# VectorE forms the last rows' low half ahead of the fourth chunk of the feed-forward output

## What was changed

In VectorE's order at the end of a pass, `low_x1` of the last chunk moves from behind `norm2(f, 3)` to directly behind `normalise1(b, C - 1)`. Only the 15 passes with both parts have another order by it. All instructions and all semaphores stay the same.

```diff
@@ -912,10 +912,9 @@
                     norm2(f, 2)
                 if att:
                     normalise1(b, C - 1)
+                    low_x1(b, C - 1)
                 if ffn:
                     norm2(f, 3)
-                if att:
-                    low_x1(b, C - 1)
 
             def first_weights():
 
```

## The computation

```python
q, k, v = proj(Wq), proj(Wk), proj(Wv)         # x is (16, 512, 256), 16 heads of 16
qf, kf = softplus(q) + 1e-6, softplus(k) + 1e-6
# for each token t, per head:
kv = kv + outer(kf_t, v_t);  z = z + kf_t
out_t = (qf_t @ kv) / (qf_t . z + 1e-6)
x = layernorm(x + out @ Wo.T)
h = concat([x, -x])
h = 2 * relu(s0 * h @ where(k0, 1, -1))         # 512 -> 1024
h = 2 * relu(s1 * h @ where(k1, 1, -1))         # 1024 -> 1024
h = s2 * h @ where(k2, 1, -1)                   # 1024 -> 256
x = layernorm(x + h)
```

## The kernel as it stood

| what | value |
|---|---|
| median of 3 runs | 1187.82 us |
| profiled execution / its span | 1187.84 us / 1186.0 us |
| mean granted clock of TensorE | 0.977 of full speed |
| PE busy | 1140.6 us (96%) |
| DVE busy | 781.9 us (66%) |
| ACT busy | 416.7 us (35%) |
| POOL busy | 198.6 us (17%) |
| chain that ended last | PE 87%, DVE 7%, DMA 4%, issue 1%, POOL 1% |
| L612 ACT high half of x1 (128x256), mean | 417 ns |
| x1t<-x1p transposing DMA, issue to landing, median | 2.6 us |

### Its profile

The page is one execution under the profiler, slowest core; times in us unless marked ns, Lnnn a source line. Parts: engine busy times, 40 slices in busy tenths (PEclk is TensorE's granted clock), DMA queues, the critical chain, the costliest instruction groups (busy, mean ns, idle before and its releaser), DMA issues.

```text
span 1186.0 us, 21760 instructions
## 1 busy us (share of the span) xinstructions
PE 1140.6 (96%) x7968; PEld 657.6 (55%) x7968; DVE 781.9 (66%) x1503; ACT 416.7 (35%) x785; POOL 198.6 (17%) x455
## 2 busy tenths in 40 slices
PE   5689999999999999999999999999999999999988
PEld 3345655555565565656556565555656556565544
DVE  5665757677575776757577575766757577575742
ACT  4333251613416142251614325152341614325132
POOL 2010210302122030211302121030211202021011
PEclk8589999999999999999999999999999999999989
DMA  5010200101011010100101010010100101010000
GB/s 157 14 24 18 55 18 22 49 4 49 18 36 35 13 43 19 49 18 22 49 13 40 18 40 31 19 52 4 49 18 25 46 13 40 18 53 0 9 27 18
DMA packets 62030, 36.84 MB, mean 31 GB/s; under 512 B 38592, under 2 KB 57920, under 8 KB 62016
## 3 DMA queue, kind: packets, MB, share of 16 engines
q1 hardware_dynamic: 62016, 36.66, 10.9%
HBM read 19.86 MB, written 8.39 MB: 24 GB/s over the span
## 4 chain that ended last, share of the span: by engine, by line
PE 87%; DVE 7%; DMA 4%; issue 1%; POOL 1%; ACT 0%; SPq 0%; POOLq 0%; DVEq 0%
PE ffn_ps L442 38%; PE s_ps L364 7%; PE ffn_ps L456 6%; PE att_ps L407 6%; PE att_ps L418 5%; PE ffn_ps L428 5%; PE s_ps L428 5%; PE att_ps L337 4%; PE s_ps L327 4%; DMA x1t<-x1p 3%; PE att_ps L401 2%; DVE st L774 2%; PE att_ps L388 2%; DVE y L815 1%; PE s_ps L347 1%
## 5 line engine op out<-in xcount | busy, mean ns | idle before, releaser
L442 PE MATMUL ffn_ps<-h,w 128*128 128x512 f16 x2048 | 475.3, 380 | 0.0
L442 PEld LDWEIGHTS ffn_ps<-h,w 128*128 128x128 f16 x2048 | 190.6, 98 | 239.5 <-issue 39.0
L630 ACT ACTIVATE h<-ffn_ps 128x512 f16<-128x512 f32 x192 | 112.8, 596 | 379.9 <-PE ffn_ps L442 373.8
L806 DVE SCALAR_TENSOR_TENSOR h<-ffn_ps,h 128x512 f16<-128x512 f32 x192 | 127.6, 677 | 130.6 <-ACT h L630 130.5
L752 DVE TENSOR_TENSOR s_sb<-s_ps,causal 128x512 f32<-128x512 f32 x256 | 167.2, 685 | 33.9 <-PE s_ps L364 28.9
L456 PE MATMUL ffn_ps<-w,h 128*128 128x256 f16 x1024 | 122.1, 273 | 0.0
L976 POOL TENSOR_TENSOR rs<-mv,consts 128x1 f32<-128x1 f32 x64 | 12.1, 189 | 629.8 <-DVE mv L778 629.8
L759 DVE RECIPROCAL den<-den 128x256 f32<-128x256 f32 x64 | 111.4, 1742 | 0.0
L456 PEld LDWEIGHTS ffn_ps<-w,h 128*128 128x128 f16 x1024 | 97.6, 98 | 22.9 <-issue 7.9
L364 PE MATMUL s_ps<-q_par,kf 32*128 32x256 f32 x1024 | 95.6, 444 | 11.7 <-DVE s_sb L752 8.0
L612 ACT ACTIVATE x1p<-x 128x256 f16<-128x256 f32 x64 | 26.7, 417 | 226.8 <-DVE x L792 226.8
(11 more groups left out here) (70 smaller groups left out, 1313.0 us busy)
## 6 DMA issues: line engine op xcount, KB each, us to landing
xt_sb<-x_t_dram SPq DMA_DIRECT2D x16, 512.0 KB, 3.5
x_sb<-x_dram SPq DMA_DIRECT2D x64, 128.0 KB, 2.0
out_dram<-y SPq DMA_DIRECT2D x64, 128.0 KB, 1.9
h<-k_dram SPq DMA_DIRECT2D x1, 1024.0 KB, 9.4
x1t<-x1p SPq DMA_TRANSPOSE x64, 2.6
h<-k_dram SPq DMA_DIRECT2D x1, 512.0 KB, 6.8
wk<-wk_t_dram SPq DMA_DIRECT2D x1, 256.0 KB, 2.8
wq<-wq_t_dram SPq DMA_DIRECT2D x1, 256.0 KB, 4.6
```

The lines of the kernel that those rows point to most:

```text
L442: mm = pe.matmul(ps[:], w1[:, d, m * P:(m + 1) * P], h1[:, h, d, :], start=(d == 0 and h == 0), stop=(d == FT - 1 and h == 1))
L630: act.activation(to[:, 0, m, :], of, ACT.Relu).then_inc(high_ready.sem, 1)
L806: dve.scalar_tensor_tensor(out=to[:, 1, m, :], in0=of, scalar=0.0, in1=to[:, 0, m, :], op0=ALU.max, op1=ALU.subtract).then_inc(low_ready.s ...
```

## Measured

New time over old: 1.0043, so close to no change.

| | before | with the change |
|---|---|---|
| median | 1186.81 us (1186.17 to 1188.64, 6 runs) | 1192.59 us (1191.01 to 1193.24, 6 runs) |
| ratio, 95% interval | 1 | 1.0043 (1.0032 to 1.0054) |
| profiled execution / span | 1187.84 / 1186.0 us | 1192.67 / 1190.9 us |
| mean granted clock of TensorE | 0.977 | 0.980 |

The kernel is 5.8 us slower; the forecast was 7.8 us slower, at 1195.6 us in a range of 1190.0 to 1199.5.

The account below looks back on a forecast made before the run. TensorE was taken to bound the loop (87% of the chain). 14 passes losing 0.6 us, 8.4 us, less 0.6 us kept at the last hand-over, gave 7.8 us slower: 1195.6 us, range 1190.0 to 1199.5.

Parts of the forecast that it names:

- The transpose goes out 0.6 us earlier: Start of the feed-forward input layer: last rows' transpose issued 0.6 us earlier; TensorE starts at 640.66 instead of 641.26.
- The fourth chunk's sum starts 0.9 us later: VectorE's sum at 638.1 instead of 637.17, delaying GpSimd's statistics, ScalarE's last normalisation and the next first exponential; low half near 653.0.
- ScalarE and VectorE alternate with hardly a gap: From first exponential to clamps: the fourth low half of the first hidden layer ends near 653.0 instead of 652.10.
- The slack at the eighth tile: Between the fourth low half freeing its PSUM bank and TensorE's eighth hidden tile at 652.47: 0.2 to 0.37 us.
- A pass is 0.6 us longer: Eighth tile starts 0.9 - 0.3 = 0.6 us later, early start only waited away; 14 passes hand on 8.4 us.
- The way to the other side: ScalarE and VectorE chain absorbs 0.9 us before the eighth tile; 15 times 0.6 us gained, about 1178.9 us; faster 0.12.

## Looking back

### Why the prediction was right, and which terms were mis-sized

The main cause. The kernel got 5.8 us slower (1186.81 to 1192.59 us) because VectorE's sum and statistics of the fourth chunk start 0.85 us later. ScalarE's last normalisation follows them, and the next pass's first exponential stands behind it in the same queue. The chain of exponential, logarithm, features and low halves starts 0.76 us late by that, and the eighth hidden tile, which needs the PSUM bank that the fourth low half frees, waits 0.88 us in each of 14 passes. Of the 0.76 us, 0.31 are taken up by slack there, so a pass grows by 0.45 us, from 70.71 to 71.16, although its transpose goes out 0.60 us earlier. With the change in place and only that normalisation moved behind the second logarithm, the wait fell to 0.19 us and the kernel took 1183.6 us. With only TensorE's second value projection moved ahead of the eighth tile, the chain stayed 0.76 us late, but nothing waited for it, and the kernel took 1176.78 us.

1. The transpose goes out 0.6 us earlier and TensorE takes it, inside its 0.70 us of idle: right. The first hidden tile came 0.60 us earlier after the start of the key projection (3.69 against 4.29 us), and the wait for the transpose was gone in 14 hand-overs. The mean of about 0.77 us that was read for 15 of the 16 waits mixed two kinds: 1.79 us in the first, which the change does not touch, and 0.69 to 0.70 in the 14 that it does.

2. The fourth chunk's sum starts 0.9 us later and all of it reaches the fourth low half, by way of the last normalisation and the first exponential: the right path, too large a term. The sum came 0.85 us late, and ScalarE's normalisation and exponential 0.76 us. The 0.09 us between them were gained on GpSimd, whose work from its first operation to ScalarE's start took 638.47 to 639.70, 1.23 us, before, and 642.61 to 643.75, 1.14 us, after. The forecast had taken GpSimd's time as fixed.

3. From the exponential on, ScalarE and VectorE alternate with hardly a gap, so the delay arrives whole at the fourth low half: right. Exponential and low half were both 0.76 us late (4.00 against 3.24, and 15.89 against 15.13 us).

4. The slack at the eighth tile is about 0.3 us: right within its own range of 0.2 to 0.37. The low half ended 0.37 us ahead of the tile before the change and 0.06 us ahead of it after, so 0.31 us could be used.

5. A pass is 0.6 us longer: the term that was mis-sized. It is 0.76 - 0.31 = 0.45 us, and the traces have 71.16 against 70.71 us. The forecast was 0.9 - 0.3. Over the 15 hand-overs and the 14 late tiles the sum is 14 x (0.60 + 0.45) - 15 x 0.60 = 5.7 us, against the forecast of 7.8. Between the first hidden tiles of the first and of the last hand-over the two traces differ by (1142.15 - 75.76) - (1136.29 - 75.61) = 5.7 us.

6. The way to the other side, in which the chain absorbs the delay and only the gain of 0.6 us a pass is left: it did not come, but its size was right. With TensorE's second value projection moved ahead of the eighth tile, a pass took 70.10 us, 0.61 less than before. (15 times 0.6 us off 1187.82 is 1178.8; the forecast had 1178.9.)

7. What the forecast did not have: the last pass, 1 us shorter in the changed trace. From its first hidden tile to the end it took 1186.0 - 1136.29 = 49.7 us before and 1190.9 - 1142.15 = 48.8 after, which TensorE's clock accounts for (below). That is why the two profiled spans differ by 4.9 us and not 5.7.

8. That the sum of 5.7 us equals the 5.8 between the medians is in part luck, as the shorter last pass should leave 4.7. Times of one kernel spread by more than that 1 us, and its runs with a higher granted clock were the faster ones: of 23 of the kernel before, 12 with a mean granted clock of 0.977 took 1187.38 to 1190.13 us, and 4 with 0.981 took 1185.92 to 1186.71. The interval of the ratio, 1.0032 to 1.0054, allows 3.8 to 6.4 us. The stretch between the first hidden tiles of the first and the last hand-over leaves out both ends:

| kernel | that stretch, us | from there to the end, us |
|---|---|---|
| before | 1060.68 | 49.7 |
| with the change | 1066.39 | 48.8 |
| with the change, last normalisation behind the second logarithm | 1057.09 | 49.9 |
| with the change, value projection ahead of the eighth tile | 1051.73 | 48.8 |
| before, last normalisation behind the second logarithm | 1060.68 | 49.9 |
| low half between the fourth chunk's sum and statistics | 1059.21 | 48.7 |

Two alternatives fell, and a third reading was confirmed. VectorE's own queue did not make the loss: with its order as changed, the exponential was back at 3.26 us after the start of the key projection when only ScalarE's last normalisation was moved behind the second logarithm. It is not free of delay, though. The clamp that the exponential reads starts 0.61 us later with the change (2.53 against 1.92 us), hidden behind ScalarE's normalisation; with the normalisation out of the way the exponential starts at 3.26 us in VectorE's changed order and at 2.64 in the order before. Nor did ScalarE's order hide a gain of its own: the same move on the kernel before gave 1188.19 us against 1187.47, a ratio of 1.0 (0.999 to 1.0009), and the stretch of the table was the same to 0.01 us. And the loss follows the delay: with the low half between the sum and the statistics, the exponential was 0.24 us late instead of 0.76, the tile waited 0.36 us instead of 0.88, and the kernel took 1185.47 us.

The Trainium skill, "PSUM — Partial Sum Buffer", section "Engine vs sequencer instructions", calls the queues of ScalarE, VectorE and GpSimd strict first-in first-out. The traces agree: the exponential's input was ready at 643.48 (VectorE's clamp, 642.79 plus 0.69), but it started at 644.26, behind the normalisation of 643.75.

### What to carry to other kernels

When one engine's instruction is moved ahead of another, follow what was pushed back as far as what was pulled forward, through the in-order queue of every engine that it feeds: here a normalisation of finished output, which nobody in the next pass needs, stood ahead of the next pass's first exponential. A gain ahead of a chain with 0.31 us of slack is kept whole only if the delay of that chain stays under the slack; look for the next place where the two meet, here a PSUM bank, and try to put independent work of the waiting engine there (1.73 us of value projection turned 5.8 us lost into about 10 us won, of which about 9 lie inside the passes). When a changed kernel's waits show a new row with about as many entries as there are passes, that row is where the price is paid, but not its size: here it had 12.3 us, while most of the waits of 15.7 us ahead of it had gone, and the loss was 5.8. The size is the difference in the length of a pass.

### What was not expected of the hardware

TensorE's clock in the last pass. In each row stand a stretch and its length, the busy us (and instructions) of PE, PEld, DVE, ACT and POOL, the mean granted clock, and the DMA share and GB/s; the first block is the kernel before, the second the changed one:

```profile
1136.00:1139.00 3.00, 2.71 (x7) 1.02 (x8) 0.18 (x1) 0.60 (x1) 0.00 (x0) 0.50 0.37 129
1139.00:1142.00 3.00, 3.00 (x9) 0.99 (x7) 1.20 (x2) 0.99 (x2) 0.00 (x0) 0.53 0.00 0
1142.00:1145.00 3.00, 3.00 (x15) 1.37 (x14) 2.08 (x4) 1.99 (x4) 0.00 (x0) 1.00 0.00 0
```

```profile
1142.00:1145.00 3.00, 2.85 (x7) 1.05 (x8) 0.32 (x1) 1.05 (x2) 0.00 (x0) 0.52 0.33 117
1145.00:1148.00 3.00, 3.00 (x14) 1.34 (x13) 1.75 (x3) 1.73 (x3) 0.00 (x0) 0.91 0.00 0
```

In the kernel before, TensorE idled 4.22 us ahead of the first hidden tile at 1136.29, and the clock stood at its lower level, 1.2 GHz (0.50), until about 1141.8, when it was back at 2.4 GHz, 5.5 us after that tile's start. With the change TensorE idled 3.62 us ahead of 1142.15, and the clock was back at about 1145.5, after 3.4 us. The 2.1 us fewer at half clock are worth about 1 us. The rest of the run from the first hidden tile was 49.7 to 49.9 us in the three kernels that idled 4.22 to 4.26 us there (the kernel before, and the two with ScalarE's last normalisation moved), and 48.7 to 48.8 in the three that idled 3.62 to 3.63. So with 0.6 us less idle went another 1 us, in one profile of each of six kernels. The Trainium skill, "TensorE: Matmul & The Clock Gate", section "What's actually happening", says that the throttled state is the default and that activity releases it; these stretches agree, with 0.50 right behind the idle time and 1.00 after some us of work. The idle times inside the loop, 0.70 us before and 0.88 after, left the clock at 1.00.

GpSimd's first operation of the statistics took 0.28 us where it fell under VectorE's low half (638.31 to 638.70), which reads two tiles of SBUF, and 0.19 us after the change, where VectorE was between instructions (642.53 to 642.79). Over all 64 its median fell from 265 to 192 ns. Where it fell under an instruction of VectorE, it ended just behind it: at 638.75 against 638.70. The Trainium skill, "GPSIMD Engine Reference", section "1. Specifications", says that GpSimd shares its SBUF interfaces with VectorE and contends with instructions that read two inputs there. The durations agree with that; no run took it apart.
